# Two graph-attention layers on one Trainium2 core: the first head's rows spread by TensorE, and elu's ScalarE steps in two tiles

## The chip, the cores and the metric

The kernel runs on one core of a Trainium2 chip. The metric is the device time of one execution in microseconds; less is better. The kernel before took 1780.34, 1782.49 and 1782.73 us in three runs, a median of 1782.49. The profile was taken in an execution of its own.

## The reference

Two graph networks, each of two graph-attention layers, are applied one after the other to 1250 nodes of 768 values with 20000 random edges; each is followed by a residual sum and a layer norm. Cut to one attention layer, this is computed:

```python
h = (x @ W).reshape(n, heads, out_c)
al_s, al_d = einsum('nhc,hc->nh', h, a_src), einsum('nhc,hc->nh', h, a_dst)
e = leaky_relu(al_s[src] + al_d[dst], 0.2)
ex = exp(e - segment_max(e, dst)[dst])
alpha = ex / (segment_sum(ex, dst)[dst] + 1e-16)
out = segment_sum(h[src] * alpha[:, :, None], dst) + bias
```

The first layer of the first network has 8 heads of 96 values, concatenated and put through elu; this is the layer that the change touches. Its second layer has one head of 768. The second network has 4 heads of 512 and one of 768, and self loops.

## The kernel before, in words

The edges become dense matrices: `counts[source, destination]` on 10 tiles of 125 sources (`P` = 125, `T` = 10, `N` = 1250), and `nomask`, which is large where there is no edge. The work of a head is then dense. VectorE, ScalarE, TensorE, GpSimd and SyncE each have a program of their own, in the order in which it is written; semaphores tie them together. SyncE and GpSimd issue the DMAs, each on its own queue in program order.

A head `g` of the first layer goes through these steps.

1. **Row maxima** (`maxima`, `row_maxima`, VectorE, L1448): for each of 10 tiles the maximum over the source scores of all nodes where there is an edge. For this the score row `al_src` of the head has to stand on all 125 partitions. `store_rows` (L519) stores the score rows of all 8 heads, which TensorE has turned (L771) and ScalarE copied out (L1111); `load_as` (L528) loads one row, repeated over the partitions, into the buffer `as_0`. All heads share that buffer, so the load for head `g` waits until the maxima of head `g - 1` are done (`m_done`).
2. **p rows**: VectorE's small steps end in `pcol` (L1480), two columns per tile. TensorE turns them (`turn_m`, L787), ScalarE copies them out (`m_out`, L1117), SyncE stores them (L532) and loads them back, repeated over the partitions, into `p_b` (L539), once the head before has read its own for the last time (`sub_done`).
3. **Weights** (`weights_of`): for each tile VectorE adds and takes a maximum (`sub`, L1499), ScalarE takes Exp (L1127), VectorE multiplies by the counts (`mul`, L1514). The tile goes to TensorE, which sums it with the features of the head (`aggregate_0`, L805).
4. **Sums and elu of the head before**, put between these tiles by `activate(t)`: ScalarE takes the sums out (L1147) at tile 0, TensorE turns them (L817), VectorE inverts them (L1536), TensorE spreads them (L829), and at tile 8 VectorE scales the features (L1542). ScalarE then runs `elu_exp`, which is Exp (L1161) and Relu (L1163), VectorE adds the two at tile 10 (`elu_sum`, L1550), and ScalarE and VectorE make the two f16 halves (L1168, L1557), which SyncE stores (L546, L549).

On VectorE the order is written out: maxima of head 0; then for each `g` the maxima of head `g + 1` and the weights of head `g`. At the eighth pass there is no maxima step, and at the ninth only the last head's elu.

The second layers and the first head of the second network (`G0`, `G2`, `G1`) already have another way to put a row on all partitions. `spread_row` (TensorE, L778) multiplies a column of scores, repeated over 128 columns, by the identity, ten products for one row in three pieces of 500, 375 and 375; `row_out_of` (ScalarE, L1225) copies the pieces out of PSUM, and `second_row` (VectorE, L1603) does so for the second p row.

The lines that set the order around the change, in the kernel before:

```python
            store_rows(0, HA, 0)          # SyncE
            load_as(0)
            load_as(1)
            row_of_m(0)

            pe.wait_ge(al_done, 1)        # TensorE
            turn_scores(0, HA, 7)
            turn_m(0)

            scores_out(HA, 0, 7)          # ScalarE
            m_out(0)

            maxima(0)                     # VectorE
            for g in range(HA + 1):
```

Of the kernel before, what the change touches and what calls it, by code (L numbers as in the profile page):

```python
# [19 lines left out]
def gnn_kernel(nc, x, src, dst, w1_0, as1_0, ad1_0, b1_0, w2_0, as2_0, ad2_0, b2_0,  # L20
# [10 lines left out]
    P = 125  # L31
# [25 lines left out]
    with ExitStack() as ctx:  # L57
# [278 lines left out]

        def rows(g):

            return g + 1 - (g >= G0) - (g >= G1) - (g >= G2)

        EARLY, LATER = [(0, 500), (500, 500)], [(1000, 250)]
        T_PART = sum(w for _, w in EARLY) // P
# [4 lines left out]

        def spreads(g, n):

            return n + 6 * (G0, G1, G2).index(g)  # L350

        def spread(g, n):

            return n + 9 * (G0, G1, G2).index(g)

        def h1_in_dram(eng, n):

# [149 lines left out]
        def _(sp):  # L507
# [13 lines left out]
                sp.wait_ge(row_stored, 16 * (nth + 1))  # L521

            def load_as(g):
                if g >= 1:
                    sp.wait_ge(m_done, g)
                if g > G0:
                    sp.wait_ge(lo_done, 10 * HL[g])
                sp.dma_start((as_0 if g < HA else as_b)[0:P], as_rows[g].partition_broadcast(P)).then_inc(asb_in, 16)  # L528
# [74 lines left out]
            for b in range(T):  # L603
                job_io(BATCH[b])
            store_rows(0, HA, 0)
            load_as(0)
            load_as(1)
            row_of_m(0)
            for g in range(HA + 1):
                if g + 1 < HA:  # L610
                    row_of_m(g + 1, lambda: load_as(g + 2) if g + 2 < HA else None)
# [46 lines left out]
        def _(pe):  # L658
# [123 lines left out]

            def turn_m(g, bank=7):
                pe.wait_ge(m_done, g + 1)
                if g >= 1:
                    pe.wait_ge(mt_used, rows(g) - 1)
                nc.tensor.transpose(PS[0:2 * T, bank, P:2 * P], pcol[0:P].rearrange("p a t -> p (a t)"), ident[0:P, 0:P]).then_inc(mt_done, 1)  # L787

# [20 lines left out]
            def turn_z(n, row):  # L809

                pe.wait_ge(zi_done, 3 * (n + 1))
                if n < HA:
                    pe.wait_ge(mt_used, min(n + 3, HA))
                elif n < HA + HB:
                    pe.wait_ge(mt_used, rows(n + 1))
                for t in range(T):
                    last = nc.tensor.transpose(PS[0:P, 7, 2 * P + t:2 * P + t + 1], zb[row:row + 1, t * P:(t + 1) * P],  # L817
                                               ident[row:row + 1, row:row + 1])
                last.then_inc(zt_done, 1)
# [11 lines left out]
                last.then_inc(zp_done, 1)  # L831

            pe.wait_ge(al_done, 1)
            turn_scores(0, HA, 7)
            turn_m(0)
            for g in range(HA):
                if g + 1 < HA:
                    turn_m(g + 1)
# [221 lines left out]
        def _(act):  # L1060
# [51 lines left out]

            def m_out(g, bank=7):
                act.wait_ge(mt_done, rows(g))
                if g >= 1:
                    act.wait_ge(m_stored, 16 * (rows(g) - 1))
                nc.scalar.activation(row_out[0:2 * T, 1, :], PS[0:2 * T, bank, P:2 * P], ACT.Copy).then_inc(mt_used, 1)  # L1117

# [38 lines left out]
            def elu_exp(n, width, g, at):  # L1157

                v, e = elu_in(n, at)
                act.wait_ge(v_done, n + 1)  # L1160
                nc.scalar.activation(e[0:width], v[0:width], ACT.Exp, bias=b1[0:width, g:g + 1]).then_inc(exp_v_done, 1)  # L1161
                act.wait_ge(exp_v_done, n + 1)
                nc.scalar.activation(v[0:width], v[0:width], ACT.Relu, bias=b1[0:width, g:g + 1]).then_inc(e_done, 1)  # L1163

# [10 lines left out]
            for b in range(T):  # L1175
                act.wait_ge(cnt_done, b + 1)
                if b >= 1:
                    act.wait_ge(cb_ready, 3 * b)
                for q, (c, w) in pieces():
                    nc.scalar.activation(ct[0:P, c:c + w], PS[0:P, q, 0:w], ACT.Copy).then_inc(ct_ready, 1)  # L1180
                if b == 8:
                    jobs_stored(act)
                for q, (c, w) in pieces():
                    nc.scalar.activation(nomask[0:P, b, c:c + w], PS[0:P, q, 0:w], ACT.Relu,
                                         bias=bigc[0:P], scale=-BIG).then_inc(cnt_free, 1)
                if b + 1 < T:
                    x_high(b + 1)
                count_blocks(b)
                act.wait_ge(lin_done, b + 1)
                if b == 7:  # L1190
                    act.wait_ge(job_lo, N_A)
                for i in range(2):
                    last = nc.scalar.activation(h0[0:P, b, 4 * i:4 * i + 4, 0:CA],
                                                PS[0:P, 6 + i, 0:FH].rearrange("p (h c) -> p h c", c=CA),
                                                ACT.Copy, scale=1.0 / W_SCALE)
                last.then_inc(lin_used_a, 1)
                split_jobs(BATCH[b])
            scores_out(HA, 0, 7)
            m_out(0)
            for g in range(HA + 1):  # L1200
                if g + 1 < HA:
                    m_out(g + 1)

                def activate(t):
                    if t == 0:
                        act.wait_ge(a_used, T * g)
                        sums_out(slice(CA, CA + 1), 3 * ((g - 1) % 2))
                    if 5 <= t < 8:
                        z_out(g - 1, CA, [t - 5])
                    if t == 8:  # L1210
                        elu_exp(g - 1, CA, g - 1, 2)
                    if t == 10:
                        elu_high(g - 1, CA, 2)

                if g < HA:
                    weights_of(g, activate if g >= 1 else None)
                else:
                    for t in range(T + LAG):
                        activate(t)

            def row_out_of(g, n, row, parts, banks_):

                for i, (bank, (c, w)) in enumerate(zip(banks_, parts)):
                    act.wait_ge(spread_done, spread(g, n + i + 1))
                    nc.scalar.activation(row[0:P, c:c + w], PS[0:P, bank, 0:w], ACT.Copy).then_inc(spread_used, 1)  # L1225

            def second_layer(g, nth, d0):
                for t in range(T):
# [51 lines left out]

            def elu(n):
                elu_exp(n, 128, n, 0)
                elu_high(n, 128, 0)
                split_jobs(late_of(n))
                act.wait_ge(ul_done, n + 1)

            for k in range(HB):
                n = HA + k * CC
                if k >= 1 and n - 1 != ELU_W:
                    elu(n - 1)  # L1290
                act.wait_ge(z_done, k + 1)
                sums_out(slice(0, 1), 3 * (5 * k % 2))
                z_out(HA + k, 128, range(3))
                elu(n)
                if 1 <= k + 1 < HB:
                    m_out(G1 + k + 1)
                for c in range(1, CC - 1):
                    elu(n + c)

                def beside(t):  # L1300
                    if t >= LAG and k + 2 < HB:
                        head_high(k + 2, t - LAG)
                    if t == BESIDE_W:
                        split_jobs(LATE_AT[k * CC + CC - 2])
                    if k + 2 == HB and t == 5:
                        elu_exp(ELU_W, 128, ELU_W, 0)
                    if k + 2 == HB and t == 7:
                        elu_high(ELU_W, 128, 0)
                        split_jobs(late_of(ELU_W))

                if k + 1 < HB:
                    weights_of(G1 + k + 1, beside)
# [4 lines left out]
        def _(dve):  # L1317
# [136 lines left out]
            def maxima(g, midway=None):  # L1454
# [3 lines left out]
                    row_maxima(mx, as_z, junk if g == G0 else junk_out, T_PART * P, N)  # L1458
                    link(nc.vector.tensor_tensor(mx[0:P], mx[0:P], mx_part[0:P], ALU.max))
                else:  # L1460
                    if g == G1:
                        dve.wait_ge(spread_used, spreads(g, 3))
                    else:
                        dve.wait_ge(asb_in, 16 * rows(g))
                    row_maxima(mx, as_0 if g < HA else as_b, junk, 0, N, midway)
                link(nc.vector.tensor_tensor(mx[0:P], mx[0:P], al_dst[0:P, g, :], ALU.add))

                link(nc.vector.tensor_scalar(mtmp[0:P], mx[0:P], -BIG / 10, BIG, ALU.is_lt, ALU.mult))
# [3 lines left out]
                nc.vector.tensor_scalar(al_low[0:P, g % 2, :], al_src[0:P, g, :], SLOPE, None, ALU.mult)  # L1472
                nc.vector.tensor_scalar(al_rest[0:P, g % 2, :], al_src[0:P, g, :], 1 - SLOPE, None, ALU.mult)
                if g >= 1:
                    if g - 1 in (G0, G1):
                        dve.wait_ge(spread_done, spread(g - 1, 9))
                    else:
                        dve.wait_ge(mt_done, rows(g - 1))
# [4 lines left out]
            def weights_of(g, evac=None):  # L1483
# [4 lines left out]
                def sub(t):  # L1488
                    j = j0 + t
                    if t == 0:  # L1490
                        if g in (G0, G1, G2):
                            dve.wait_ge(spread_used, spreads(g, 6))
                            dve.wait_ge(spread_used_v, spreads(g, 6) // 2)
                        else:
# [66 lines left out]
            def low_of_head(n):  # L1561
                elu_low(n, CA, 2)
                dve.wait_ge(ul_done, n + 1)

            maxima(0)
            for g in range(HA + 1):
                if g + 1 < HA:
                    if g >= 2:
# [21 lines left out]
            def scores(g, t, to, acc, weights):  # L1590
# [3 lines left out]
                for i, al in enumerate((al_src, al_dst)):  # L1594
                    nc.vector.tensor_tensor_reduce(out=to[0:P, i], in0=acc, in1=weights[0:P, i], scale=1.0 / W_SCALE,  # L1595
                                                   scalar=0.0, op0=ALU.mult, op1=ALU.add,
                                                   accum_out=al[0:P, g, t:t + 1]).then_inc(al_sum, 1)

            def second_row(g):

                for i, (bank, (c, w)) in enumerate(zip((0, 1, 2), PIECES)):
                    dve.wait_ge(spread_done, spread(g, 6 + i + 1))
                    nc.vector.tensor_copy(p_b[0:P, 1, c:c + w], PS[0:P, bank, 0:w]).then_inc(spread_used_v, 1)  # L1603

            def second_layer(g, nth, d0):
                if g == G2:
# [156 lines left out]
```

## Time and profile before

| | us |
|---|---|
| median of three runs | 1782.49 |
| lowest and highest run | 1780.34 and 1782.73 |
| the profiled execution | 1780.64 |
| its span in the trace | 1778.8 |
| TensorE busy in the span | 1432.1 |
| VectorE busy in the span | 1232.7 |
| ScalarE busy in the span | 567.8 |

The span runs from the first to the last instruction of the trace, and the profiled execution's own time has a little around it. Times of the rows are microseconds from the start of the span. In the rows PE is TensorE's matmuls, PEld its weight loads, DVE is VectorE, ACT is ScalarE and SPq is SyncE's queue. An fp32 product is two records of TensorE. L numbers are lines of the kernel before. The first layer's heads run from about 242 us to about 685 us of the span.

### The profile page before, as it was taken

The page shows a single profiled execution, that of the slowest core. Times are in us where ns is not written, and L with a number is a line of the kernel's source. Part 1 is how long each engine was busy: PE and PEld are TensorE (multiplying, and loading weights), DVE is VectorE, ACT ScalarE, POOL GpSimd, SP SyncE. Part 2 cuts the span into 40 slices and gives each one's busy share as a digit, 9 for nine tenths or more (in the row PEclk, how much of TensorE's full clock was granted, in tenths as well). Part 3 has the DMA queues.
Part 4 walks back from the last instruction along what each step waited for, and adds up shares of the span by engine and source line. Part 5 has one row for each costly group of instructions (what it writes and reads, how often), then busy time and mean ns, then how long its engine had stood idle before and what let it go on. Part 6 is the DMA issues. An engine that isn't in the chain of part 4 may idle for free.

```text
span 1778.8 us, 20916 instructions
## 1 busy us (share of the span) xinstructions
PE 1432.1 (81%) x7610; PEld 982.4 (55%) x7610; DVE 1232.7 (69%) x1806; ACT 567.8 (32%) x726; POOL 87.2 (5%) x156
## 2 busy tenths in 40 slices
PE   6899933645567568959889989899999698999797
PEld 3576721322333337847677645455555356887586
DVE  7788858999999974888536736675875932114874
ACT  3245412334344451123112523443534531000420
POOL 6000000000000000000000000000000001000000
PEclk9999976877787788969889999899999899999899
DMA  3245211111111033501433323555435345110032
GB/s 102 57 124 178 92 33 57 43 53 54 39 54 46 17 91 108 148 36 56 118 122 91 94 88 62 99 137 89 100 64 108 68 53 205 61 61 21 1 104 79
DMA packets 96661, 142.94 MB, mean 80 GB/s; under 512 B 53830, under 2 KB 71038, under 8 KB 93987
## 3 DMA queue, kind: packets, MB, share of 16 engines
q1 hardware_dynamic: 85714, 82.60, 18.7%
q0 software_dynamic: 10864, 59.19, 11.0%
q8 instruction: 57, 0.93, 0.2%
q14 instruction: 26, 0.21, 0.0%
HBM read 103.29 MB, written 38.47 MB: 80 GB/s over the span
## 4 chain that ended last, share of the span: by engine, by line
PE 49%; DVE 27%; issue 9%; DMA 8%; ACT 5%; DVEq 1%; POOL 1%; SPq 0%; ACTq 0%; POOLq 0%
PE PS L706 13%; PE PS L890 11%; DVE ring L1448 7%; PE PS L709 7%; PE PS L969 5%; DVE ring L1499 4%; DVE areg L1514 4%; PE PS L747 4%; DMA h1s<-hl_out 4%; DVE ring L1514 3%; PE PS L805 3%; PE PS L778 1%; DVE areg L1521 1%; ACT ring L1127 1%; PE PS L697 1%
## 5 line engine op out<-in xcount | busy, mean ns | idle before, releaser
L969 PE MATMUL PS<-areg,hreg 125*128 125x375 f16 (+1 forms) x1440 | 265.8, 342 | 9.2 <-DVE wbuf L1542 7.5
L805 PE MATMUL PS<-areg,hreg 125*128 125x375 f32 (+1 forms) x480 | 205.5, 577 | 53.8 <-DVE areg L1514 53.8
L1127 ACT ACTIVATE ring<-ring,al_low 125x1250 f32<-125x1250 f32 x140 | 187.0, 1336 | 169.2 <-DVE ring L1499 167.8
L890 PE MATMUL PS<-hreg,areg 125*125 125x385 f16 (+1 forms) x1200 | 209.4, 335 | 13.7 <-ACT areg L1135 13.0
L1499 DVE SCALAR_TENSOR_TENSOR ring<-p_b,al_rest 125x1250 f32<-125x1250 f32 x140 | 210.9, 1514 | 6.2 <-DMA p_b<-p_rows 3.8
L969 PEld LDWEIGHTS PS<-areg,hreg 125*128 125x128 f16 x1440 | 140.9, 98 | 126.0 <-DVE wbuf L1542 8.2
L890 PEld LDWEIGHTS PS<-hreg,areg 125*125 125x125 f16 x1200 | 165.7, 140 | 55.5 <-issue 13.3
L805 PEld LDWEIGHTS PS<-areg,hreg 125*128 125x128 f32 x480 | 96.3, 211 | 143.5 <-issue 84.5
L1595 DVE CUSTOM_DVE_ANT_0 wbuf<-PS,wbuf 125x768 bf16<-125x768 f32 x40 | 36.7, 955 | 137.6 <-ACT hreg L1231 118.6
L1514 DVE SCALAR_TENSOR_TENSOR areg<-ring,counts 125x1250 f32<-125x1250 f32 x80 | 116.4, 1455 | 11.9 <-ACT ring L1127 11.8
L1448 DVE CUSTOM_DVE_ANT_0 ring<-wbuf,nomask 125x1250 bf16<-125x1250 f32 x80 | 111.5, 1455 | 18.9 <-DMA wbuf<-as_rows 18.6
L747 PE MATMUL PS<-areg 128*125 x528 | 109.7, 351 | 17.0 <-issue 10.0
L706 PE MATMUL PS<-wbuf,xt 128*125 128x512 f16 x360 | 114.4, 387 | 7.8 <-DVE hreg L1685 5.9
L787 PE MATMUL PS<-ident,pcol 125*20 125x125 f32 x11 | 3.9, 350 | 138.2 <-DVE pcol L1480 138.2
L706 PE MATMUL PS<-areg,ring 128*125 128x384 f16 (+1 forms) x520 | 112.5, 334 | 2.3 <-DMA ring<-h1s 2.2
L1372 DVE TENSOR_SCALAR areg<-areg,p_b 128x1250 f16 x176 | 96.2, 589 | 26.0 <-PE PS L747 16.8
L747 PEld LDWEIGHTS PS<-areg 128*125 x528 | 71.6, 137 | 53.9 <-issue 37.7
L706 PE MATMUL PS<-areg,xt 128*125 128x384 f16 (+1 forms) x360 | 87.8, 344 | 1.1 <-DMA xt<-x1t 1.1
L1514 DVE SCALAR_TENSOR_TENSOR ring<-ring,counts 125x1250 f32<-125x1250 f32 x60 | 87.2, 1454 | 0.5
L1521 DVE TENSOR_TENSOR areg<-ring,areg 125x1250 f16<-125x1250 f32 x60 | 86.9, 1452 | 0.0
L1231 ACT ACTIVATE hreg<-PS 125x768 f16<-125x768 f32 x20 | 16.2, 810 | 221.0 <-PE PS L706 221.0
L706 PEld LDWEIGHTS PS<-areg,ring 128*125 128x125 f16 (+1 forms) x520 | 72.5, 140 | 17.5 <-DMA ring<-h1s 2.5
(207 smaller groups left out, 2028.1 us busy)
## 6 DMA issues: line engine op xcount, KB each, us to landing
xt<-x1t POOLq DMA_DIRECT2D x40, 375.0 KB, 3.3
p_b<-p_rows SPq DMA_DIRECT2D x11, 1220.7 KB
hreg<-in_L_gnn_W SPq DMA_DIRECT2D x48, 256.0 KB, 4.7
h1s<-hl_out SPq DMA_DIRECT2D x28, 312.5 KB, 7.0
ring<-h1s POOLq DMA_DIRECT2D x10, 875.0 KB, 4.8
stage<-in_L_gnn_W SPq DMA_DIRECT2D x32, 192.0 KB, 5.3
w2b_s<-arow SPq DMA_DIRECT2D x32, 192.0 KB, 6.3
wbuf<-as_rows SPq DMA_DIRECT2D x8, 610.4 KB
```

The costliest lines, as they stand in the source:

```text
L706: last = nc.tensor.matmul(o, lhs(k, l), rhs(k, 0, c, w), start=k == 0 and l == 0, stop=k == chunks - 1 and l == 1)
L709: last = nc.tensor.matmul(o, lhs(k, 0), rhs(k, 1, c, w), start=False, stop=False)
L747: last = nc.tensor.matmul(PS[0:P, q, 0:w], oh_dst[:, slot * GRP + k, :], oh_src[:, slot * GRP + k, c:c + w], start=False, stop=False)
L805: last = nc.tensor.matmul(PS[:, bank + q, 0:w], h0[0:P, t, g, :], a32[0:P, t, c:c + w], start=t == 0, stop=t == T - 1)
L890: last = nc.tensor.matmul(PS[0:P, b + i, 0:w], ahl[0:P, la, t, d * P:(d + 1) * P], hl2[0:P, lh, t, c:c + w], start=begin and la + lh == 0, ...
L969: last = nc.tensor.matmul(PS[:, bank + q, 0:w], lhs, ahl[0:P, l, t, c:c + w], start=t == 0 and i == 0, stop=t == T - 1 and i == len(terms) ...
L1127: nc.scalar.activation(ring[0:P, j % 2, :], ring[0:P, j % 2, :], ACT.Exp, bias=al_low[0:P, g % 2, t:t + 1]).then_inc(exp_done, 1)
L1372: nc.vector.tensor_scalar(oh_src[:, slot * GRP + k, :], node_iota, edge_cols[:, bass.ds(g * GRP + k, 1)], None, ALU.is_equal)
L1448: nc.vector.tensor_tensor_reduce(out=junk_[0:P, junk_free(), 0:end - c], in0=row[0:P, c:end], in1=nomask[0:P, t, c:end], scale=1.0, scalar ...
L1499: nc.vector.scalar_tensor_tensor(out=ring[0:P, j % 2, :], in0=p_b[0:P, 0, :], scalar=al_rest[0:P, g % 2, t:t + 1], in1=p_b[0:P, 1, :], op0 ...
L1514: nc.vector.scalar_tensor_tensor(out=to, in0=ring[0:P, j % 2, :], scalar=1.0, in1=counts[0:P, t, :], op0=ALU.min, op1=ALU.mult).then_inc(m ...
L1521: nc.vector.tensor_tensor(ahl[0:P, 1, t, :], ring[0:P, 2 + j % 2, :], ahl[0:P, 0, t, :], ALU.subtract).then_inc(lo_done, 1)
```

## The change

The first head's score row no longer comes from memory: TensorE spreads it, and ScalarE copies it into `as_z` (the tile `zb`), so `as_0` is free for the second head's row, which SyncE loads right behind the store. The first head's two p rows are spread by TensorE too, ScalarE copies the first and VectorE the second out, the latter between the maxima of the first and of the second head. The turn, the copy, the store and the two loads of head 0 go away. Apart from that `elu_exp` is cut in two: Exp stays at tile 8, Relu (`elu_relu`) is called at tile 9, behind that tile's Exp of the weights. In the other places both are called one behind the other. The counts of the semaphores follow. The functions `row_out_of` and `second_row` are moved up unchanged.

```diff
         def rows(g):
-            return g + 1 - (g >= G0) - (g >= G1) - (g >= G2)
+            return g - (g >= G0) - (g >= G1) - (g >= G2)
...
         def spreads(g, n):
-            return n + 6 * (G0, G1, G2).index(g)
+            return n + 6 * (0, G0, G1, G2).index(g)
         def spread(g, n):
-            return n + 9 * (G0, G1, G2).index(g)
+            return n + 9 * (0, G0, G1, G2).index(g)
...
             def load_as(g):
-                if g >= 1:
+                if g >= 2:
                     sp.wait_ge(m_done, g)
...
             store_rows(0, HA, 0)
-            load_as(0)
             load_as(1)
-            row_of_m(0)
             for g in range(HA + 1):
...
             def turn_m(g, bank=7):
                 pe.wait_ge(m_done, g + 1)
-                if g >= 1:
+                if rows(g) > 1:
                     pe.wait_ge(mt_used, rows(g) - 1)
...
                 if n < HA:
-                    pe.wait_ge(mt_used, min(n + 3, HA))
+                    pe.wait_ge(mt_used, min(n + 2, HA - 1))
...
             pe.wait_ge(al_done, 1)
+            spread_row(al_src[0:P, 0, :], (0, 1, 2), PIECES)
             turn_scores(0, HA, 7)
-            turn_m(0)
+            pe.wait_ge(m_done, 1)
+            pe.wait_ge(spread_used, spreads(0, 3))
+            spread_row(pcol[0:P, 0, :], (3, 4, 5), PIECES)
+            spread_row(pcol[0:P, 1, :], (0, 1, 2), PIECES)
+            pe.wait_ge(spread_used_v, spreads(0, 6) // 2)
             for g in range(HA):
...
             def m_out(g, bank=7):
                 act.wait_ge(mt_done, rows(g))
-                if g >= 1:
+                if rows(g) > 1:
...
                 nc.scalar.activation(e[0:width], v[0:width], ACT.Exp, bias=b1[0:width, g:g + 1]).then_inc(exp_v_done, 1)
+
+            def elu_relu(n, width, g, at):
+
+                v, _ = elu_in(n, at)
                 act.wait_ge(exp_v_done, n + 1)
                 nc.scalar.activation(v[0:width], v[0:width], ACT.Relu, bias=b1[0:width, g:g + 1]).then_inc(e_done, 1)
...
+            row_out_of(0, 0, as_z[:, :], PIECES, (0, 1, 2))
             scores_out(HA, 0, 7)
-            m_out(0)
+            row_out_of(0, 3, p_b[:, 0, :], PIECES, (3, 4, 5))
             for g in range(HA + 1):
...
                     if t == 8:
                         elu_exp(g - 1, CA, g - 1, 2)
+                    if t == 9:
+                        elu_relu(g - 1, CA, g - 1, 2)
...
             def elu(n):
                 elu_exp(n, 128, n, 0)
+                elu_relu(n, 128, n, 0)
                 elu_high(n, 128, 0)
...
                     if k + 2 == HB and t == 5:
                         elu_exp(ELU_W, 128, ELU_W, 0)
+                        elu_relu(ELU_W, 128, ELU_W, 0)
...
-                    if g == G1:
+                    if g in (0, G1):
                         dve.wait_ge(spread_used, spreads(g, 3))
                     else:
                         dve.wait_ge(asb_in, 16 * rows(g))
-                    row_maxima(mx, as_0 if g < HA else as_b, junk, 0, N, midway)
+                    row_maxima(mx, as_z if g == 0 else as_0 if g < HA else as_b, junk, 0, N, midway)
...
                 if g >= 1:
-                    if g - 1 in (G0, G1):
+                    if g - 1 in (0, G0, G1):
                         dve.wait_ge(spread_done, spread(g - 1, 9))
...
                     if t == 0:
-                        if g in (G0, G1, G2):
+                        if g in (0, G0, G1, G2):
                             dve.wait_ge(spread_used, spreads(g, 6))
                             dve.wait_ge(spread_used_v, spreads(g, 6) // 2)
...
             maxima(0)
+            second_row(0)
             for g in range(HA + 1):
```

## Rows read from the trace of the kernel before

**Rows 1.** The page's busy times of the engines, shares of the span.

```profile
PE 1432.1 (81%) x7610; PEld 982.4 (55%) x7610; DVE 1232.7 (69%) x1806; ACT 567.8 (32%) x726; POOL 87.2 (5%) x156
```

**Rows 2.** Timeline of VectorE from the first maxima on: start, length, work, [idle before].

```profile
253.95 1.46 DVE L1448 CUSTOM_DVE_ANT_0 ring<-wbuf,nomask 125x1250 bf16<-125x1250 f32 x1 [11.82 <-DMA wbuf<-as_rows]
...
268.94 0.16 DVE L1480 SCALAR_TENSOR_TENSOR pcol<-al,mcol 125x10 f32<-125x10 f32 x1
275.87 1.46 DVE L1448 CUSTOM_DVE_ANT_0 ring<-wbuf,nomask 125x1250 bf16<-125x1250 f32 x1 [6.77 <-DMA wbuf<-as_rows]
...
290.93 2.94 DVE L1499 SCALAR_TENSOR_TENSOR ring<-p_b,al_rest 125x1250 f32<-125x1250 f32 x2
```

**Rows 3.** The chain that ended last, in order of time: start, length, what.

```profile
242.53 0.42 PE PS L771
...
243.27 3.89 DMA as_rows<-row_out
247.18 6.75 DMA wbuf<-as_rows
```

**Rows 4.** Waits of VectorE: total us, times, longest.

```profile
DVE areg L1514 <- ACT ring L1127: 11.8, 9, 1.7
```

**Rows 5.** Timelines of VectorE, TensorE and ScalarE at the second layer's spread.

```profile
776.44 0.16 DVE L1480 SCALAR_TENSOR_TENSOR pcol<-al,mcol 125x10 f32<-125x10 f32 x1
...
776.65 7.71 PE L778 MATMUL PS<-ident,pcol 125*128 125x125 f32 x40 [5.44 <-DVE pcol L1480]
...
781.32 0.48 ACT L1225 ACTIVATE p_b<-PS 125x375 f32<-125x375 f32 x1 [0.80 <-PE PS L778]
...
785.05 2.95 DVE L1499 SCALAR_TENSOR_TENSOR ring<-p_b,al_rest 125x1250 f32<-125x1250 f32 x2
```

**Rows 6.** Windows: length, busy time per engine, granted clock, DMA share, GB/s.

```profile
242.00:244.00 2.00, 0.40 (x1) 0.14 (x1) 0.13 (x1) 0.27 (x1) 1.10 (x2) 0.50 0.14 22
254.00:260.00 6.00, 0.00 (x0) 0.00 (x0) 6.00 (x9) 0.00 (x0) 0.00 (x0) 0.50 0.00 0
776.00:784.00 8.00, 7.35 (x39) 7.35 (x40) 1.52 (x7) 1.55 (x3) 0.00 (x0) 0.57 0.01 3
```

**Rows 7.** Timeline of TensorE at the second network's first spread of p rows.

```profile
966.00 4.70 PE L778 MATMUL PS<-ident,pcol 125*128 125x125 f32 x40 [0.31 <-issue]
```

**Rows 8.** Timelines of VectorE and ScalarE at the second head's last tiles.

```profile
361.53 1.51 DVE L1499 SCALAR_TENSOR_TENSOR ring<-p_b,al_rest 125x1250 f32<-125x1250 f32 x1
...
365.61 1.46 DVE L1514 SCALAR_TENSOR_TENSOR areg<-ring,counts 125x1250 f32<-125x1250 f32 x1 [1.20 <-ACT ring L1127]
366.98 1.45 DVE L1550 SCALAR_TENSOR_TENSOR ring<-ring 96x1250 f32<-96x1250 f32 x1
...
361.64 1.34 ACT L1161 ACTIVATE ring<-ring,b 96x1250 f32<-96x1250 f32 x1 [1.53 <-DVE ring L1542]
363.01 1.34 ACT L1163 ACTIVATE ring<-ring,b 96x1250 f32<-96x1250 f32 x1
364.25 1.32 ACT L1127 ACTIVATE ring<-ring,al_low 125x1250 f32<-125x1250 f32 x1
```

**Rows 9.** Timelines of SyncE's queue, VectorE and TensorE in the last heads.

```profile
617.89 0.27 SPq L539 DMA_DIRECT2D p_b<-p_rows  x1
...
629.90 2.95 DVE L1499 SCALAR_TENSOR_TENSOR ring<-p_b,al_rest 125x1250 f32<-125x1250 f32 x2 [3.82 <-DMA p_b<-p_rows]
...
659.50 6.16 PE L805 MATMUL PS<-areg,hreg 125*128 125x500 f32 x12 [1.92 <-DVE areg L1514]
```

**Rows 10.** Windows of TensorE (busy, granted clock, DMA) and timeline of VectorE.

```profile
394.00:396.00 2.00, 2.00 (x12) 1.00 0.00 0
450.00:452.00 2.00, 2.00 (x4) 0.54 0.00 0
...
446.11 0.22 DVE L1536 RECIPROCAL rz<-PS 125x10 f32<-125x10 f32 x1 [0.97 <-PE PS L817]
...
458.21 1.46 DVE L1514 SCALAR_TENSOR_TENSOR areg<-ring,counts 125x1250 f32<-125x1250 f32 x1 [1.73 <-ACT ring L1127]
```

More of the change, by code:

```diff
@@ L1197, in _, with row_out_of @@
                 split_jobs(BATCH[b])
+            def row_out_of(g, n, row, parts, banks_):
+                for i, (bank, (c, w)) in enumerate(zip(banks_, parts)):
+                    act.wait_ge(spread_done, spread(g, n + i + 1))
+                    nc.scalar.activation(row[0:P, c:c + w], PS[0:P, bank, 0:w], ACT.Copy).then_inc(spread_used, 1)
+            row_out_of(0, 0, as_z[:, :], PIECES, (0, 1, 2))
             scores_out(HA, 0, 7)
-            m_out(0)
+            row_out_of(0, 3, p_b[:, 0, :], PIECES, (3, 4, 5))
             for g in range(HA + 1):
@@ L1219, in _ @@
                         activate(t)
[L1221 to L1225, printed above, removed]
             def second_layer(g, nth, d0):
@@ L1563, in low_of_head, with second_row @@
                 dve.wait_ge(ul_done, n + 1)
+            def second_row(g):
+                for i, (bank, (c, w)) in enumerate(zip((0, 1, 2), PIECES)):
+                    dve.wait_ge(spread_done, spread(g, 6 + i + 1))
+                    nc.vector.tensor_copy(p_b[0:P, 1, c:c + w], PS[0:P, bank, 0:w]).then_inc(spread_used_v, 1)
             maxima(0)
+            second_row(0)
             for g in range(HA + 1):
@@ L1597, in scores @@
                                                    accum_out=al[0:P, g, t:t + 1]).then_inc(al_sum, 1)
[L1599 to L1603, printed above, removed]
             def second_layer(g, nth, d0):
```

## The prediction

> **What bounds the kernel now.** I read the page's busy times first. TensorE is busy for 81% of the span and VectorE for 69% [rows 1], but those are averages, so I went on to the stretch that the change touches, the eight heads of the first graph layer. In the timeline of that stretch, read engine by engine, VectorE is the one that works without a break, and TensorE follows it. The reader is to see three places where VectorE stands still.
>
> The first is at the start: the first head's row maxima begin at 253.95 us, after 11.82 us of idle time that a DMA ended [rows 2]. The chain of waits shows the trip: TensorE turns the scores at 242.53, the row goes out to memory (3.89 us) and comes back spread over the partitions (6.75 us) [rows 3]. The second is just behind it: the second head's maxima wait another 6.77 us, for the load of their own row [rows 2]. That load is issued only when the first head's maxima are done, since both rows use one buffer. The third is a small one inside each head: the product of the last tile (L1514) waits 1.20 us for ScalarE. The waits table has nine such waits with 11.8 us in all [rows 4]; seven of 1.20 us make 8.4, and the other two share 3.4.
>
> **The score row by TensorE.** Nothing before it changes, so the first of ten products starts when TensorE turned the scores before, at about 242.5. No row shows this in the first layer, but the second layer spreads rows with the same instructions: its products begin at 776.65, and the third ScalarE copy ends at 781.32 + 0.48 = 781.80 [rows 5]. That is 5.15 us, in a stretch with a granted clock of 0.57 on average, so mostly at the lower of its two levels (1.2 GHz); at 242 to 244 the clock is 0.50, the lower level too [rows 6]. So the maxima start at 242.5 + 5.15 + 0.05 = 247.7, not at 253.95: 6.25 us gained. Twenty products that take 7.71 us here [rows 5] take 4.70 where the clock is high [rows 7], so ten would then give 1.5 more; I take the cold price, because the clock at that spot is seen to be low.
>
> **The p rows by TensorE, and the new wait.** The maxima and the small steps behind them take 253.95 to 268.94 + 0.16 = 269.10, that is 15.15 us [rows 2], so they end at 262.85. Now VectorE meets a wait that it did not have: its three copies of the second p row stand in its queue ahead of the second head's maxima, and they wait for twenty products on TensorE. In the second layer the same step takes from 776.44 + 0.16 = 776.60 to the next VectorE work at 785.05 [rows 5], 8.45 us with the copies in it. TensorE has then been idle for some 16 us and the clock is at 0.50 in the same stretch before [rows 6], so the cold price holds; at the higher level the products take 4.70 instead of 7.71 us [rows 7], 3.0 less. So the second head's maxima start at 262.85 + 8.45 = 271.30, against 275.87 [rows 2]. **Net 4.57 us** (9.1 with both steps warm): the new wait is longer than the one it replaces, and takes back 1.7 us of the 6.25.
>
> What else hangs on this? ScalarE now does its three copies before it puts out the score rows, so the store leaves at about 248 instead of 243.27, and the second head's row is there at 248 + 3.9 + 6.75 = 258.7 [rows 3]. It has a buffer that is free, so it is needed only at 271.30: 12 us of cover. If that cover were gone, the maxima would wait for the rest of the load. On SyncE's queue one row load, one store and one load of p rows go away, on GpSimd's nothing moves. TensorE's added waits stand ahead of the second head's turn and of the first products, which are wanted only 15 us later. The first head's p rows were long there when first read at 290.93 [rows 2], so their old trip was free; putting them on TensorE gains nothing in itself.
>
> By the Trainium skill, "DMA: Bandwidth & Descriptors", the table of two cost components and the fit below it, a DMA costs about 2.0 us plus its bytes over 436e3 per us. An estimate from that for one row load, 125 x 1250 values of 4 bytes, would be 2.0 + 625000 / 436e3 = 3.4 us, so with two such loads the kernel before would have reached the second maxima at 247.2 + 3.4 + 15.15 + 3.4 = 269.2, and the sum would be 5.75 - 2.1 = 3.6 us. The trace does not agree: the first load took 6.75 us [rows 3] and the wait for the second 6.77 [rows 2], and these are used.
>
> **Elu's two steps in two tiles.** Before, ScalarE does Exp of elu at 361.64, its Relu at 363.01, and only then the Exp of the last tile at 364.25, ending at 365.57; VectorE's product starts at 365.61 [rows 8]. The last tile's input is ready at 361.53 + 1.51 = 363.04. With Relu moved behind it, that Exp runs from 363.08 to 364.42 and the product starts at 364.46: **1.15 us** earlier. Relu then ends near 365.79, and elu's sum, 1.37 us behind the product (366.98 - 365.61), wants it at 365.83. So it just fits; what is late next is Relu, with 0.04 to spare.
>
> This happens in the seven passes from the second head's on. In the first five the next head follows VectorE directly, so 5 x 1.15 = **5.75 us**. In the sixth it is lost: VectorE next waits for the load of the last head's p rows, issued at 617.89 behind the last read, landing for 629.90, with 3.82 us of idle time [rows 9], which grows to 5.0. In the seventh TensorE takes twelve matmul records in a row, 6.16 us from 659.50 [rows 9], so it is the bound and I count 0; at most the stall itself, 1.2. At the eighth pass and in the other graph layer the two steps still stand one behind the other: 0.
>
> **The sum.** 4.57 + 5.75 = 10.3 us. The profiled execution took 1780.64 us (span 1778.8 and 1.84 around it); less 10.3 this is 1770.3. The median of the runs, 1782.49, lies 1.85 above the profiled execution. From the median the sum gives **1772.2**, which I take.
>
> **What moves by itself.** TensorE's clock does not rise at the same point in each head. In the third head it was at 1.00 by 394 to 396; in the fourth, some 50 us on, it was still at 0.54 in 450 to 452 [rows 10]. There VectorE waited 0.97 us until 446.11 and 1.73 until 458.21 [rows 10]: 2.70 us. Two of seven heads had it by the waits table. The change moves the start of every head, so this number can come out otherwise: one late head is 2.7 us.
>
> **Rivals.**
> - The stall only moves: Relu is late for elu's sum, and VectorE waits there as long as before. For it: the margin is 0.04 us. Against: a Relu that is a little late costs only that little. Then 1782.49 - 4.57 = 1777.9.
> - The first head gains nothing, since the new wait eats the early start, or head 1's row is late. It takes a wait 4.57 us longer than 8.45. For it: this wait exists. Against: I used the cold price. Then 1782.49 - 5.75 = 1776.7.
> - Slower: TensorE's clock rises late in all seven heads. Five more late heads cost 5 x 2.70 = 13.5: 1770.3 + 13.5 = 1783.8, above the median before. It decides from the fourth extra late head on (10.3 / 2.7). For it: the place of the rise follows the start of a head, and all starts move. Against: in this trace only two of the seven are late.
> - The change doesn't do what it says: the trip stays on the path. Against: no read of the first head waits for a DMA any more.
>
> **The numbers.** The forecast has 0.76, the first rival 0.09, the second 0.06, late clocks in nearly all heads 0.06, the fourth 0.03. The low end is 1770.3 less one late head (2.7) and a warm first spread (1.5): 1766. The high end takes in both partial rivals and two more late heads (1772.2 + 5.4): 1778. A measurement can tell about 0.2%, 3.6 us, so faster means under 1778.9: 0.88; the late clocks and the fourth rival give 0.08 for the same and 0.04 for slower.
>
> **What would show it.** In the changed kernel's timeline: the first maxima at about 247.7, the second head's at about 271.3 behind copies of p rows on VectorE; the second head's row landed by 259; seven waits of 1.20 us gone from the product's line; a longer wait (5.0) for the last p rows; no wait of elu's sum for Relu. I am wrong if the second maxima start after 274, if elu's sum waits by over 0.5 us a head, or if the heads' clock rises late in five or more.

## The result, and the profile after

The changed kernel took 1768.84 us (median of four runs, 1766.41 to 1770.60), the kernel before 1782.61 beside it (1780.34 to 1785.50). The ratio is 0.9914, with a 95% interval of 0.9896 to 0.9931: 0.86% faster, which is 15.3 us, while 13.8 us lie between the medians. (The ratio compares runs made beside each other; the quotient of two medians differs from it by up to 0.0016 in this document.) The two profiled executions, 1770.60 and 1780.64 us, stand 10.0 us apart. The forecast was 1772.2, from 1766 to 1778.

First the start of the heads. The p columns are VectorE's `pcol`, the last step of a head's maxima; they mark the heads below. The rows are from the timelines of the changed kernel's VectorE, TensorE and SyncE queue (start, length, work, idle time before and what ended it):

```profile
247.71 1.46 DVE L1460 CUSTOM_DVE_ANT_0 ring<-zb,nomask 125x1250 bf16<-125x1250 f32 x1 [5.55 <-ACT zb L1209]
...
262.69 0.16 DVE L1492 SCALAR_TENSOR_TENSOR pcol<-al,mcol 125x10 f32<-125x10 f32 x1
268.78 1.89 DVE L1581 COPY p_b<-PS 125x500 f32<-125x500 f32 x3 [5.92 <-PE PS L776]
270.58 1.45 DVE L1460 CUSTOM_DVE_ANT_0 ring<-wbuf,nomask 125x1250 bf16<-125x1250 f32 x1
...
242.55 4.60 PE L776 MATMUL PS<-ident,al 125*128 125x125 f32 x20 [5.27 <-DVEq L1453]
262.91 7.17 PE L776 MATMUL PS<-ident,pcol 125*128 125x125 f32 x40 [15.54 <-DVE pcol L1492]
...
247.86 0.33 SPq L519 DMA_DIRECT2D as_rows<-row_out  x1
249.38 0.26 SPq L528 DMA_DIRECT2D wbuf<-as_rows  x1
```

Against [rows 2] the first maxima start 6.24 us earlier, at 247.71 in place of 253.95, and no DMA ends the wait. The second start at 270.58 in place of 275.87, 5.29 us earlier. Between the two stands the new wait, 5.92 us for TensorE's products, and the copies behind it. The store left at 247.86 and had landed 1.52 us later, when the load of the second head's row was issued.

Then the place where elu was cut, at the last tiles of a head in the same kernel, VectorE first, then ScalarE:

```profile
507.80 1.51 DVE L1511 SCALAR_TENSOR_TENSOR ring<-p_b,al_rest 125x1250 f32<-125x1250 f32 x1
509.23 2.95 DVE L1526 SCALAR_TENSOR_TENSOR areg<-ring,counts 125x1250 f32<-125x1250 f32 x2
512.09 1.45 DVE L1562 SCALAR_TENSOR_TENSOR ring<-ring 96x1250 f32<-96x1250 f32 x1
...
507.92 1.34 ACT L1164 ACTIVATE ring<-ring,b 96x1250 f32<-96x1250 f32 x1 [1.53 <-DVE ring L1554]
509.34 1.34 ACT L1130 ACTIVATE ring<-ring,al_low 125x1250 f32<-125x1250 f32 x1
510.59 1.32 ACT L1170 ACTIVATE ring<-ring,b 96x1250 f32<-96x1250 f32 x1
```

In [rows 8] the product of the last tile waited 1.20 us. Here the two products (L1526, x2) run one behind the other, and elu's sum (L1562) follows without a wait, though Relu ends only 0.18 us before it. From head to head VectorE takes 48.66 us (the p columns at 481.39, 530.05 and 578.71), where it took 49.8 (335.11, 384.95, 434.77).

Last the rows that lose something: VectorE's waits in the passes of the first seven heads (total, times, longest), and two places in the timelines of VectorE and TensorE:

```profile
DVE areg L1526 <- ACT ring L1130: 4.8, 3, 1.7
DVE rz L1548 <- PE PS L815: 3.1, 4, 1.0
...
621.61 2.95 DVE L1511 SCALAR_TENSOR_TENSOR ring<-p_b,al_rest 125x1250 f32<-125x1250 f32 x2 [5.07 <-DMA p_b<-p_rows]
...
650.88 4.48 PE L803 MATMUL PS<-areg,hreg 125*128 125x500 f32 x12 [1.92 <-DVE areg L1526]
```

Of the nine waits of [rows 4] the seven of 1.20 us are gone. Three waits of 1.5 to 1.7 us are left, at 353.07, 404.36 and 602.13: three heads in which TensorE's clock rose late ("late heads" from here on), where the kernel before had two. The wait for the last p rows grew from 3.82 [rows 9] to 5.07 us.

### The profile page after: what moved, and what is told of

Its sections match the earlier page's. It is cut to its first block, busy times and chain, and to the rows that moved or that the text cites. A ratio compares the mean times of both kernels' runs of the same rounds, so it can differ in the third digit from the quotient of the medians.

```text
span 1768.7 us, 21040 instructions
## 1 busy us (share of the span) xinstructions
PE 1446.7 (82%) x7669; PEld 996.7 (56%) x7669; DVE 1234.2 (70%) x1809; ACT 570.7 (32%) x731; POOL 86.2 (5%) x156
## 4 chain that ended last, share of the span: by engine, by line
PE 54%; DVE 26%; issue 7%; DMA 6%; ACT 5%; DVEq 1%; POOL 0%; ACTq 0%; SPq 0%; POOLq 0%
PE PS L704 14%; PE PS L893 11%; PE PS L707 7%; DVE ring L1460 7%; PE PS L972 7%; PE PS L803 5%; DVE ring L1511 4%; DMA h1s<-hl_out 4%; PE PS L745 4%; DVE areg L1526 3%; DVE ring L1526 3%; PE PS L776 2%; PE PS L827 1%; DVE hl_out L1569 1%; PE PS L695 1%
## 5 line engine op out<-in xcount | busy, mean ns | idle before, releaser
L1526 DVE SCALAR_TENSOR_TENSOR areg<-ring,counts 125x1250 f32<-125x1250 f32 x80 | 116.4, 1455 | 5.1 <-ACT ring L1130 4.8
L1460 DVE CUSTOM_DVE_ANT_0 ring<-wbuf,nomask 125x1250 bf16<-125x1250 f32 x70 | 97.6, 1454 | 0.3
L1526 DVE SCALAR_TENSOR_TENSOR ring<-ring,counts 125x1250 f32<-125x1250 f32 x60 | 87.2, 1454 | 0.5
L1138 ACT ACTIVATE areg<-ring 125x1250 f16<-125x1250 f32 x60 | 74.7, 1245 | 22.2 <-DVE ring L1526 11.3
```

The source lines that it names most:

```text
L1460: nc.vector.tensor_tensor_reduce(out=junk_[0:P, junk_free(), 0:end - c], in0=row[0:P, c:end], in1=nomask[0:P, t, c:end], scale=1.0, scalar ...
L1526: nc.vector.scalar_tensor_tensor(out=to, in0=ring[0:P, j % 2, :], scalar=1.0, in1=counts[0:P, t, :], op0=ALU.min, op1=ALU.mult).then_inc(m ...
```

## The experiments

They ran on three chips, on which the kernel before takes 1789 to 1795 us, and not the 1782.6 of the first comparison. So each is told by its ratio to the kernel before on its own chip; 0.0010 is 1.8 us. The medians of the kernel before were 1789.11 on the first of these chips (each part alone, the changed kernel with the turns later, ScalarE copies), 1794.59 and 1792.99 on the second (the other runs), and 1790.22 on the third.

| kernel | median us | ratio (95% interval) |
|---|---|---|
| changed kernel, first comparison | 1768.84 | 0.9914 (0.9896 to 0.9931) |
| changed kernel again | 1780.23 | 0.9904 (0.9876 to 0.9931) |
| changed kernel, third chip | 1775.00 | 0.9906 (0.9891 to 0.9922) |
| elu alone | 1783.67 | 0.9962 (0.9948 to 0.9976) |
| rows alone | 1783.78 | 0.9963 (0.9949 to 0.9976) |
| kernel before, turns later | 1785.47 | 0.9952 (0.9935 to 0.9969) |
| changed kernel, turns later | 1767.16 | 0.9876 (0.9857 to 0.9894) |
| ScalarE copies | 1770.70 | 0.9894 (0.9879 to 0.9910) |
| ScalarE copies, third chip | 1770.06 | 0.9883 (0.9865 to 0.9902) |
| copies behind | 1776.65 | 0.9916 (0.9895 to 0.9936) |
| copies behind, third chip | 1767.77 | 0.9865 (0.9847 to 0.9882) |
| ScalarE copies and turns later | 1766.22 | **0.9831 (0.9804 to 0.9859)** |
| kernel before, loads later | 1796.53 | 1.0002 (0.9982 to 1.0022) |

### The two parts, one at a time

To the kernel before, only the cut of elu:

```diff
...
                     if t == 8:
                         elu_exp(g - 1, CA, g - 1, 2)
+                    if t == 9:
+                        elu_relu(g - 1, CA, g - 1, 2)
...
```

The lines left out define `elu_relu` and call it right behind `elu_exp` in the other places, as in the changed kernel.

> The kernel before with Relu of elu one tile later, nothing else. My theory: every early head gets 1.17 us shorter (48.66 from head to head in place of 49.83), the seven waits of 1.20 us at the product go, and elu's sum does not wait for Relu; five heads carry it through (5.9 us), the sixth loses it at the load of the last p rows, the last adds 1 to 2. So 1782.6 - 7 = about 1775.6, give or take one late rise of TensorE's clock (2.7). First and second maxima stay at 253.95 and 275.87. Rival (the elu part is worth nothing by itself, the gain is all at the start): 1782.6, and the head spacing stays 49.8.

In the changed kernel, only the cut taken back:

```diff
                     if t == 8:
                         elu_exp(g - 1, CA, g - 1, 2)
-                    if t == 9:
                         elu_relu(g - 1, CA, g - 1, 2)
```

> The changed kernel with Relu back in its old tile, so only the first head's rows are spread by TensorE. My theory: second maxima at 270.6 in place of 275.87, 5.3 us, and seven waits of 1.20 us are back: 1782.6 - 5.3 = 1777.3, give or take a late rise (2.7). Rival (most of the 13.8 us of the medians comes from the rows, through later heads or the second layer): 1771 to 1773.

Elu alone gave 0.9962, 6.8 us; rows alone 0.9963, 6.6 us. Both rivals fall: each part is worth about half. In the trace of elu alone the early heads are 48.67 us apart (p columns at 433.28 and 481.95), the 1.20 us waits are gone, and three heads are late. In the trace of rows alone these waits are back, the first at 359.36:

```profile
359.36 1.46 DVE L1525 SCALAR_TENSOR_TENSOR areg<-ring,counts 125x1250 f32<-125x1250 f32 x1 [1.20 <-ACT ring L1130]
```

> The changed kernel itself, on the chip of the experiments. If the change is additive, near the product of its two parts alone (0.9962 x 0.9963 = 0.9925) or a little below, as in its first comparison (0.9914); late heads, two to four, decide the place of a run in it. Rival (the parts overlap): above 0.994.

The product of the two ratios is 0.9925. The changed kernel came out at 0.9914, 0.9904 and 0.9906. It was not run on the chip of its two parts; the last of the three is on the third chip, as the base for two more experiments:

> The changed kernel, as the base for the two that follow on the same chip. Ratio to before 0.990 to 0.992, two to four late heads.

So the parts add up within the intervals.

### What moves by itself: the late rise of the clock

The turns of the head sums (TensorE's ten transposes of one column each, step 4 of a head) and VectorE's reciprocal, one tile later each:

```diff
             def z_step(n, t):
-                if t == 1:
+                if t == 2:
                     turn_z(n, CA)
...
-                    if t == 3:
+                    if t == 4:
                         invert_z(g - 1)
```

> The changed kernel, with TensorE's ten small turns of the head sums behind the second tile's products in place of the first's, and VectorE's reciprocal one tile later. If these turns, coming just behind the first cold tile, are what keeps the clock from rising, then no head rises late: waits at the reciprocal and of 1.5 to 1.7 at the product go, head spacing 48.7 in all, and the three late heads of the changed kernel's profile give back 8 us: about 1762 to 1764, with a narrower spread. Rival (the late rise follows something else, as the place of the head's start alone): two or three late heads remain and the time stays near 1768.8. Second rival (the turns now come too late): every head waits at the reciprocal and the time is over 1769.

> The kernel before, with the ten small turns one tile later and nothing else of the change. My theory: the late rise of the clock is the kernel before's own, two or three heads of seven at 2.7 us each, so it falls by 5 to 8 us (ratio 0.9955 to 0.997), the head spacing is 49.8 in all heads, the seven waits of 1.20 us stay. Set beside the run of the changed kernel with the same edit (ratio 0.9876) this gives what the change is worth without that luck: 5.3 at the start, 5.9 in five heads, 1 to 2 in the last, 12 to 13 us. Rival (late heads come only with the change's shorter heads): ratio 1.000.

TensorE's timeline and windows (length, busy time, granted clock, DMA) in the second head of the changed kernel, as it is:

```profile
334.33 4.54 PE L803 MATMUL PS<-areg,hreg 125*128 125x500 f32 x6 [3.92 <-DVE areg L1526]
338.79 2.25 PE L815 MATMUL PS<-ident,zb 1*125 1x1 f32 x10
340.98 9.32 PE L803 MATMUL PS<-areg,hreg 125*128 125x500 f32 x18
...
340.00:346.00 6.00, 6.00 (x12) 0.50 0.00 0
346.00:350.00 4.00, 4.00 (x12) 0.93 0.00 0
```

The same head with the turns later:

```profile
335.64 7.23 PE L803 MATMUL PS<-areg,hreg 125*128 125x500 f32 x12 [3.92 <-DVE areg L1526]
342.81 1.25 PE L815 MATMUL PS<-ident,zb 1*125 1x1 f32 x10
343.98 4.47 PE L803 MATMUL PS<-areg,hreg 125*128 125x500 f32 x12
...
342.00:344.00 2.00, 2.00 (x14) 1.00 0.00 0
```

As it is, TensorE starts at a granted clock of 0.50, does one tile, then the ten turns; the clock stays at 0.50 until some 12 us after the first matmul. With two tiles of products ahead of the turns, it is at 1.00 when the turns begin, and they take 1.25 us in place of 2.25. VectorE's waits in the passes of the first seven heads then come down to one row, a wait at the end of the last of them for the f16 half that ScalarE makes, which the kernel before has too (1.40 us at 624.62):

```profile
DVE hl_out L1569 <- ACT hl_out L1175: 1.4, 1, 1.4
```

No head rises late any more, in either kernel: from the third head on the p columns are 48.67 us apart in the changed kernel and 49.85 in the kernel before, where up to the last head's p columns five waits of 1.2 us are the only ones left. That the order decides is shown by this; why the clock rises in time in three to five of the seven heads with the old order is not. The changed kernel comes to 0.9876 by it, 5 to 7 us below its 0.9904 to 0.9914, where 8 was expected, and its runs did not lie closer together (7.1 us). The kernel before gains 0.48% (8.6 us). My upper bound was 8 and the interval reaches from 5.6 to 11.7 us, so the direction is shown, and the size only roughly. With the turns later in both, the change is worth 0.9876 / 0.9952 = 0.9924 (13.6 us at 1789), though on two chips, and the two intervals leave some 4.5 us open either way. That is what it brings with late heads taken out of both sides.

### The new wait on VectorE

ScalarE takes the second p row out as well:

```diff
             row_out_of(0, 3, p_b[:, 0, :], PIECES, (3, 4, 5))
+            for i, (bank, (c, w)) in enumerate(zip((0, 1, 2), PIECES)):
+                act.wait_ge(spread_done, spread(0, 6 + i + 1))
+                nc.scalar.activation(p_b[0:P, 1, c:c + w], PS[0:P, bank, 0:w], ACT.Copy).then_inc(spread_used_v, 1)
...
             maxima(0)
-            second_row(0)
```

> The changed kernel, but ScalarE copies the second p row of the first head too, so VectorE goes from the first maxima straight to the second. If the new wait of VectorE costs its full length, the second maxima start at 262.9 in place of 270.58 and the time falls by 7.7 us, 1768.8 to about 1761. Rival (the second head's row is not there by then and the wait on memory comes back): the second maxima start at the landing of the load, later than 264, and the gain is smaller by that. Second rival (the first head's own weights wait for the rows now): VectorE waits at the first tile of the weights.

The timeline of VectorE in this kernel, then ScalarE's copies:

```profile
262.46 0.16 DVE L1495 SCALAR_TENSOR_TENSOR pcol<-al,mcol 125x10 f32<-125x10 f32 x1
262.54 1.45 DVE L1463 CUSTOM_DVE_ANT_0 ring<-wbuf,nomask 125x1250 bf16<-125x1250 f32 x1
...
267.91 1.16 ACT L1216 ACTIVATE p_b<-PS 125x500 f32<-125x500 f32 x2 [0.41 <-PE PS L776]
269.25 0.48 ACT L1216 ACTIVATE p_b<-PS 125x375 f32<-125x375 f32 x1 [0.18 <-PE PS L776]
```

The second maxima follow the first at once. The second head's p columns come 15.06 us behind the first (262.46 and 277.52), not 22.87 (262.69 and 285.56): 7.8 us, as expected, and both rivals of that run fall. The rows are copied by 269.73, 8 us before they are read. The time did not fall by as much: 0.9894 is 2 to 4 us below the changed kernel's ratios, not 7.7.

The other way keeps the copies on VectorE, behind the second maxima:

> The changed kernel with VectorE's three copies of the second p row moved behind the second head's maxima, still on VectorE. If of the changed kernel's 7.7 us between first and second maxima 5.9 are waiting and 1.8 are the copies, the second maxima start right behind the first (262.9 in its time), the copies stand without a wait behind them, and 5.9 us are gained: ratio 0.9904 to 0.9914 less 0.0033, about 0.987 to 0.988. Rival (TensorE's next turn, which waits for these copies, delays what follows): VectorE or ScalarE waits in the second head and the gain is under 3 us, ratio 0.989 or more.

```diff
             maxima(0)
-            second_row(0)
...
                     maxima(g + 1, lambda t: low_of_head(g - 2) if t == 1 and g >= 2 else None)
+                    if g == 0:
+                        second_row(0)
```

Its first timing, 0.9916, was in the rival's range, while its trace showed the expected 7.8 us gained before the second head's p columns and 1.7 given back after them. So I timed it again beside the changed kernel, with ScalarE's copies as a third:

> VectorE's copies behind the second maxima, beside the changed kernel on one chip. From the traces (7.8 gained before the second head's end of maxima, 1.7 given back in the first head's weights): 6 us less than the changed kernel beside it, give or take one late head (2.7). Rival (the time falls by under 3 us, as the ratio 0.9916 of its first timing has it): the gain is lost behind the heads, and the distance from the first head's p columns to the second layer's first score shows it.

> ScalarE's copies, beside the changed kernel on one chip: 7.8 us less than the changed kernel and 1.8 less than with VectorE's copies moved back, give or take one late head (2.7). Rival: as for the run before it.

Beside the changed kernel's 0.9906 on that chip, the copies moved back gave 0.9865 (7.3 us less) and ScalarE's copies 0.9883 (4.1 us less, where 7.8 was expected). The first is clear of the changed kernel's interval, so the new wait did cost time; the second's (0.9865 to 0.9902) overlaps it (0.9891 to 0.9922). The 1.8 us between the two ways came out the other way round, which these intervals cannot tell from noise; the traces have it (from the first head's p columns to the third's it is 61.04 us with the copies behind and 59.34 with ScalarE's). Why the first timing missed, and why ScalarE's copies gained less time than their trace, stays open; on that first timing's chip the kernel before spread most (1788.71 to 1798.23 beside it).

> The changed kernel with both edits: ScalarE copies all six pieces of the first head's rows, and the ten small turns come one tile later. If the two are independent, 7.8 us less than with the later turns alone (ratio 0.9876 - 0.0044 = about 0.983, some 30 us below before), no late head, second maxima right behind the first. Rival (the gains share a bound, such as the load of the last p rows): 0.986 to 0.9875.

Together, ScalarE's copies and the later turns gave 0.9831, the lowest ratio of all and some 30 us below the kernel before by it (28.4 between the medians); its interval overlaps that of the copies behind on the third chip. The second head's p columns come 15.07 us behind the first, and no head is late.

### Why the score rows' trip was short

In the kernel before, GpSimd's two loads of the second layer's vectors held back:

```diff
+            pool.wait_ge(m_done, 1)
             arows(1, arow, as2_0.rearrange("h c -> (h c)"), ad2_0.rearrange("h c -> (h c)"), (arow_used, 1))
```

> The kernel before, with GpSimd's two loads of the second layer's score vectors held back until the first maxima are done. In the changed kernel the store of the score rows landed in 1.5 us, in the kernel before in 3.9, while those two loads ran. If they are what slows the trip, the store takes 1.5 us and the row load less than 6.75 here, the first maxima start 2.4 us or more earlier, near 251, and the time falls by that. Rival (the shorter store has another cause): store 3.9 us and first maxima at 254 as before.

The chain and VectorE's timeline of that kernel:

```profile
244.90 1.51 DMA as_rows<-row_out
...
253.02 1.46 DVE L1449 CUSTOM_DVE_ANT_0 ring<-wbuf,nomask 125x1250 bf16<-125x1250 f32 x1 [9.25 <-DMA wbuf<-as_rows]
278.19 1.46 DVE L1449 CUSTOM_DVE_ANT_0 ring<-wbuf,nomask 125x1250 bf16<-125x1250 f32 x1 [10.03 <-DMA wbuf<-as_rows]
```

The store fell from 3.89 us [rows 3] to 1.51, and the first maxima stood 8.86 us behind TensorE's turn (at 244.16), not 11.42. The theory on the store holds. The time did not fall (1.0002, with an interval of 3.6 us to either side; 2.4 or more was expected), and the trace shows why the second maxima came no earlier: the loads, now issued at 268.46 and 269.02, met the second head's row, whose wait grew from 6.77 [rows 2] to 10.03 us. That collision I had not foreseen.

## Why the prediction was right, point by point

- **The score row.** Right: first maxima at 247.71, predicted 247.7. The cold price from the second layer held.
- **The p rows and the new wait.** Right, with the last term 0.7 us too dear: from the first head's p columns (262.85) to the second maxima it took 7.73 us in place of 8.45, mostly since the clock rose earlier within the products (forty records in 7.17 us, not 7.71). Net 5.29, predicted 4.57. That the wait is there and costs this is shown by the run that takes it away, 7.8 us.
- **The cover of the second head's row.** Right in effect, but the store took 1.52 us and not 3.9, as GpSimd's loads, issued at 242.61 and 243.16, were landed by about 248.2. With the 6.6 us of a load beside which nothing else ran (246.42 to 253.02 with the loads held back), the row was there near 256, against 270.58.
- **The figure of the Trainium skill.** The Trainium skill, "DMA: Bandwidth & Descriptors", in its fit of a fixed and a variable cost, gives an estimated 3.4 us for a row load. The Trainium skill has that fit from GpSimd's path; these loads are SyncE's. The runs do not agree: 6.6 us with the queue to itself. The trace shows that this load does not get the rate of that fit: while it runs alone (247.5 to 252.5 with the loads held back) the mean busy share of the sixteen DMA engines is 0.29, at 120 GB/s, as if about five of them worked, an estimate from that share. By the estimate of 3.4 us the change should have been worth 3.6 us.
- **Elu in two tiles.** Right: 1.17 us a head in five heads, predicted 1.15, and no wait of the sum for Relu in the seven passes. In the sixth it was lost as told, with the wait for the last p rows at 5.07, predicted 5.0.
- **The seventh pass: the step that failed.** I counted 0, "so it is the bound". From the last head's first weights to the reciprocal behind them it took 36.77 us in place of 38.79, 2.0 us less. With the turns later, so without late heads, it is 37.65 for the kernel before and 36.79 for the changed one: 0.9 us are elu's. The other 1.1 is the clock: TensorE's last twelve records took 6.16 us [rows 9], at a mean granted clock of 0.72, in the kernel before, and 5.04 us at 1.00, with a wait for VectorE between two tiles, in the same kernel with the turns later (655.62 to 660.66). What I took for TensorE's bound was its low clock in that one execution. The reciprocals of the kernel before and the changed one, then TensorE's records in the kernel before with the turns later:

```profile
668.69 0.22 DVE L1536 RECIPROCAL rz<-PS 125x10 f32<-125x10 f32 x1 [2.36 <-PE PS L817]
...
658.38 0.22 DVE L1548 RECIPROCAL rz<-PS 125x10 f32<-125x10 f32 x1 [1.84 <-PE PS L815]
...
655.62 2.37 PE L805 MATMUL PS<-areg,hreg 125*128 125x500 f32 x6 [1.26 <-DVE areg L1514]
658.29 2.37 PE L805 MATMUL PS<-areg,hreg 125*128 125x500 f32 x6 [0.30 <-DVE areg L1514]
```

- **The sum.** In the profiled executions: 5.29 at the start and 5 x 1.17 = 5.85 in the heads make 11.1, and the last head's p columns stand 11.18 earlier (578.71 for 589.89). The changed kernel's third late head takes 2.9 back (8.29 at the last weights) and the last head gives 2.0, so it is 10.3 at the reciprocal, and 10.0 are left in the time: predicted 10.3. That these agree is in part luck. The third late head hides 2.9, and behind the first layer, which is all that the change touches, the lead moves by itself: 11.86 at the second layer's p columns (764.58 for 776.44), 12.75 at those of the second network's fourth head (1319.51 for 1332.26), 10.27 at its last layer's (1640.62 for 1650.89). From the reciprocal to the second layer's p columns the changed kernel alone takes 106.20 us in this trace and 107.60 in the one on the third chip. With the turns later in both kernels (one trace each, on two chips) the last head's p columns stand 10.9 us earlier, counted from TensorE's first turn or product of the scores (330.82 behind it, not 341.71); with the 0.9 of the seventh pass that is 11.8, so the sum of 10.3 was some 1.5 too low in the layer itself.
- **The median.** That 13.8 us lie between the medians, and not 10.0, comes from where the profiled executions stand among the runs: 2.0 below the median for the kernel before, 1.8 above it for the changed one, whose slowest run it is. Most of a late head each is what I would make of that, but the unprofiled runs show no heads, so this is argued only. What lies between the 11.8 us of the traces without late heads and the 13.6 by the ratios of the same kernels, or the 15.3 of the first comparison, stays open.
- **The rivals.** The stall that only moves and the first head that gains nothing both fell, by the trace and by the parts alone. Late clocks came as three, not seven. Why they come was open in the prediction; the later turns show that the order of products and turns decides, and leave open what tells one head from another.

## What to carry to other kernels

Here a row that has to stand on all partitions was spread by TensorE in about 5 us, at the low clock, where a trip through memory took 11, or 9 with no other load beside it; but the copies out of PSUM belong on an engine that has nothing waiting behind them, or the new wait takes the place of the old one. In this kernel two steps, elu's Relu and the turns of the sums, went one tile later at no cost that the traces show: look which instruction on the path stands behind one that is not urgent. Before a gain of a few microseconds is judged, see what the kernel does by itself from run to run, and whether a small edit can settle that first.

## What was not expected of the hardware

- With ten one-column turns behind a single tile at the low clock, TensorE's granted clock rose late in two to four of seven heads of each such trace; with one more tile of products ahead of them it rose in time in every head of the three traces, of both kernels. It was worth 0.48% to the kernel before, with an edit that takes no work away.
- A store of 39.1 KB landed in 1.51 us alone and in 3.89 beside two loads of 384 KB each on another queue.
- The kernel before took 1782.6 us in the first comparison and 1789.1, 1790.2 and 1793 to 1795 us on the three chips of the experiments, a span of 12 us, nearly what the change itself is worth.
